# Attention over 1024 nodes: the products with the values in rows of four key tiles instead of two

## The diff under test

The burst of value products moves from behind every odd tile (two key tiles for four heads) to behind tiles 3 and 7 of a chunk (four key tiles in a row). The number and the order of the products are the same. The waits ahead of a chunk's first burst move from tile 1 to tile 3, with their counts lowered by two tiles, so that they ask for the same copies as before.

```diff
-                        if kt == 1:
-
-                            pe.wait_ge(low_copied, n)
-                            pe.wait_ge(high_copied, n + TRAIL - 1)
+                        if kt == 3:
+
+                            pe.wait_ge(low_copied, n - 2)
+                            pe.wait_ge(high_copied, n + TRAIL - 3)
                             pe.wait_ge(out_ready, r * CHUNKS + c + 1)
                             if c == 0:
                                 pe.wait_ge(v_copied, r + 1)
                             if c == 1:
                                 pe.wait_ge(v_loaded, 16 * (r + 1))
-                        if kt % 2:
-                            for pair_kt in (kt - 1, kt):
-                                values((c + 1) % 2, v_now if c else v_kept, pair_kt)
+                        if kt % 4 == 3:
+                            for four_kt in range(kt - 3, kt + 1):
+                                values((c + 1) % 2, v_now if c else v_kept, four_kt)
```

## The computation

```python
def L0(h, adj):      # h: (8, 1024, 384)
    q, k, v = split_heads(h @ Wq + bq), split_heads(h @ Wk + bk), split_heads(h @ Wv + bv)
    scores = q @ k.T / sqrt(32) + beta * adj
    scores = where(adj > 0, scores, -9e15)
    return softmax(scores) @ v
def L1(h, adj):
    q, k, v = h @ Wq.T, h @ Wk.T, h @ Wv.T + bv          # 12 heads
    a = q @ k.T * 384 ** -0.5 + adj                        # rows that are all zero give 0
    return (softmax(a) @ v) @ Wo.T + bo
h = maximum(layernorm(x), 0); x = x + L0(h, adj)
h = maximum(layernorm(x), 0); x = x + L1(h, adj)
```

## Baseline

| quantity | before |
|---|---|
| median of 3 runs | 4277.68 us (4274.27 to 4278.64) |
| profiled execution, time and span | 4277.04 us, span 4275.7 us |
| TensorE (PE) busy | 3970.6 us, 93% |
| VectorE (DVE) busy | 3384.2 us, 79% |
| ScalarE (ACT) busy | 3211.9 us, 75% |
| mean granted clock of TensorE | 0.968 of full speed |
| score products, line 813 | 1119.5 us busy |
| transposes, line 855 | 1642.6 us busy |
| products with the values, line 820 | 623.7 + 215.8 us busy |
| 700 to 740 us (attention, layer 0): PE, ACT, DVE busy | 40.00, 37.22, 33.98 us of 40 |

### Profiler output for the unedited kernel

One profiled execution on the slowest core, in us unless ns is written; L12 is line 12 of the kernel. 1 busy time (PEld: TensorE's weight loads), 2 busy tenths in 40 slices (PEclk: granted clock), 3 DMA queues, 4 the chain that ended last, 5 costly groups with the idle time before them and its releaser, 6 DMA issues. The chain is left out here.

```text
span 4275.7 us, 95995 instructions
## 1 busy us (share of the span) xinstructions
PE 3970.6 (93%) x32300; PEld 2901.5 (68%) x32300; DVE 3384.2 (79%) x6081; ACT 3211.9 (75%) x5862; POOL 373.9 (9%) x241
## 2 busy tenths in 40 slices
PE   7995989898989898999699989999999999999968
PEld 6884757575756666666488866676767667676758
DVE  7776888888888888888677768788878788787855
ACT  2223989898989898989522239898989899898951
POOL 0001020202020202020200000000000000000016
PEclk9997999999999999999799989999999999999989
DMA  5555243333333333334466763343343342524358
GB/s 196 227 230 193 72 116 81 107 90 99 93 94 96 91 97 90 97 91 106 153 246 260 274 206 96 92 106 105 93 117 89 99 123 65 135 72 116 97 165 287
DMA packets 217764, 562.41 MB, mean 132 GB/s; under 512 B 34753, under 2 KB 92513, under 8 KB 217601
## 3 DMA queue, kind: packets, MB, share of 16 engines
q1 hardware_dynamic: 204434, 505.85, 40.0%
q0 software_dynamic: 13168, 55.05, 3.8%
HBM read 384.06 MB, written 176.70 MB: 131 GB/s over the span
## 5 line engine op out<-in xcount | busy, mean ns | idle before, releaser
L627 ACT ACTIVATE rows_attend<-rows_attend,neg_max_attend 128x1024 f32<-128x1024 f32 x1538 | 1806.6, 1175 | 108.9 <-DVE neg_max_attend L703 93.3
L703 DVE CUSTOM_DVE_ANT_0 rows_attend<-s_ps_attend,bias_attend 128x1024 f32<-128x1024 f32 x1538 | 1855.6, 1216 | 31.6 <-issue 16.5
L855 PE MATMUL t_ps_attend<-ident_attend,rows_attend 128*128 128x128 f32 x12288 | 1642.6, 277 | 79.3 <-DVE probs_attend L492 39.5
L855 PEld LDWEIGHTS t_ps_attend<-ident_attend,rows_attend 128*128 128x128 f32 x12288 | 1382.3, 142 | 444.8 <-issue 222.5
L492 ACT COPY probs_attend<-t_ps_attend 128x512 f32<-128x512 f32 x2112 | 1191.6, 596 | 189.0 <-PE t_ps_attend L855 152.9
L813 PE MATMUL s_ps_attend<-k_st_attend,q_st_attend 128*128 128x512 f32 x3084 | 1119.5, 444 | 72.8 <-DVE neg_max_attend L703 68.0
L492 DVE COPY probs_attend<-t_ps_attend 128x512 f32<-128x512 f32 x966 | 666.6, 690 | 500.8 <-PE t_ps_attend L855 429.1
L813 PEld LDWEIGHTS s_ps_attend<-k_st_attend,q_st_attend 128*128 128x128 f32 x3084 | 469.0, 192 | 323.6 <-issue 287.7
L820 PE MATMUL o_ps_attend<-probs_attend,v_now_attend 128*32 128x256 f32 x9216 | 623.7, 389 | 0.0
L359 PE MATMUL qk_ps_project<-h_t_project,w_parts_project 128*128 128x512 f32 x1728 | 423.4, 400 | 0.0
L239 ACT ACTIVATE parts_project<-full_project 128x512 fp32r<-128x512 f32 x192 | 121.4, 632 | 357.8 <-DVE full_project L306 324.0
(11 more groups left out here) (58 smaller groups left out, 1941.0 us busy)
## 6 DMA issues: line engine op xcount, KB each, us to landing
q_st_attend<-q_parts SPq DMA_DIRECT2D x800, 128.0 KB, 3.1
k_st_attend<-k_parts SPq DMA_DIRECT2D x800, 128.0 KB, 3.5
q_parts<-parts_project SPq DMA_DIRECT2D x48, 1024.0 KB, 3.9
k_parts<-parts_project SPq DMA_DIRECT2D x48, 1024.0 KB, 3.9
bias_attend<-in_adj SPq DMA_DIRECT2D x40, 1024.0 KB, 5.2
adj_attend<-in_adj SPq DMA_DIRECT2D x32, 1024.0 KB, 5.3
x_project<-in_x POOLq DMA_DIRECT2D x18, 1536.0 KB, 7.4
v_now_attend<-v_rows SPq DMA_DIRECT2D x50, 512.0 KB, 3.3
```

The costliest lines, as they stand in the source:

```text
L627: nc.scalar.activation(rows[:, t % 4], rows[:, t % 4], ACT.Exp, bias=shift[:, t:t + 1], scale=-1.0, accum_out=row_sums[:, t // CT % 2, t % ...
L703: nc.vector.tensor_tensor_reduce(out=rows[:, t % 4], in0=s_ps[:, t % 2], in1=bias[:, qi], scale=-1.0, scalar=BIG, op0=ALU.add, op1=ALU.min ...
L855: last = nc.tensor.transpose(t_ps[:, half, k * P:(k + 1) * P], rows[:, t % 4, half * HALF + k * P:half * HALF + (k + 1) * P], ident[:])
```

## Expected

TensorE was taken to pace both attention stages. Waits of 1.3 us less a saving of 0.58 gave +0.7 us per 16.05 us chunk, about +134 us, lowered to +127 for layer 0's third groups: 4405 us, range 4300 to 4470.

## On the chip

Change in run time: +6.0%.

| | before | changed |
|---|---|---|
| median | 4276.81 us (4274.27 to 4278.64, 4 runs) | 4533.13 us (4531.82 to 4536.14, 4 runs) |
| ratio, 95% interval | | 1.0601 (1.0582 to 1.0619) |
| span of the profiled execution | 4275.7 us | 4530.5 us |
| TensorE busy | 3970.6 us | 3959.9 us |
| VectorE, ScalarE busy | 3384.2, 3211.9 us | 3400.3, 3180.6 us |

What follows compares the result with a forecast made beforehand.

Steps and rivals of the forecast that it cites:

- TensorE paces the plain groups before the change: Both attention stages: TensorE's groups start without gaps, busy 40.00 of 40 us from 700 to 740 us, ScalarE 37.22.
- The saving: TensorE's bursts: overlapping rounds and one entry fewer save 0.29 us per four tiles, 0.58 per chunk, at most about 110 us.
- The waits: Tiles without a burst: TensorE waits about 0.5 us in tiles 4 to 7, 0.8 in tiles 0 to 3, 1.3 per chunk.
- The strongest case for the other side: Long burst: ScalarE and VectorE keep enough work, no wait appears, saving stands, about 4180 us; chance of faster 0.12.
- Layer 0's third groups: Layer 0 attention: already held up by ScalarE, so the slowdown is a little less, +127 us instead of about +134.

## Afterwards

### Why the kernel got slower, and where the forecast fell short

**The main cause.** In the kernel before, a burst of products with the values (1.00 us of TensorE) lay in every two tiles. It hid two round trips between the engines. With bursts of 1.86 us at every fourth tile only, three tiles without one follow each other, and there TensorE waits for the round trips, while ScalarE and VectorE stand idle in the long burst. A plain chunk went from 16.05 to 17.53 us. Of layer 1's 96 chunks 80 grew by these 1.48 us, which makes 118 of the 133.7 us that the stage grew by; the other 16 lie where one graph follows another. In layer 0 it is 56 chunks and 83 of 122.0 us, and the others, its third groups and the chunks beside them, grew by about 1.0 us each. Together the two stages hold the step from 4277 to 4533 us. ScalarE's round trip is the first: transposes waited 275.8 us for its copies, against 36.0 us before. Behind it lies VectorE's: with ScalarE's exponentials moved into the burst, the transposes' waits for ScalarE fell to 31.9 us, those of the scores for VectorE rose from 79.7 to 255.3 us, and the time was 4448 us. With the copies of ScalarE cut from 512 to 128 columns the changed kernel took 4388 us, with VectorE's cut 4512 us, with both cut 4260 us: 145, 21 and 273 us back. Both cuts give more than the sum of each alone, since VectorE's chain shows only once ScalarE's is shorter: with VectorE's cut alone a plain chunk stayed at 17.5 us. The 77 us by which the changed kernel with both cuts stays above the kernel before with both cuts (4183 us) were not tried away; its trace shows shorter waits of the same two kinds and a burst of 1.87 us, no dearer than two short ones.

The forecast was slower, 4405 us, in a range of 4300 to 4470 us. The direction and the kind of cause were right; the measured 4533 us lies outside the range, and the step of 256 us is twice the 127 us forecast. Point by point:

**TensorE paces the plain groups before the change: nearly right.** With ScalarE's copies cut, the kernel before took 4207 us, 1.6% less. By the first and last scores layer 0 gained 47.3 us and layer 1 33.5 us; a larger fill by GpSimd in these kernels takes about 12 us of that away again. With both cut it took 4183 us. Much quicker engines beside TensorE gave 2%, and a plain chunk went from 16.05 to 15.77 and 15.68 us, so up to 0.37 us of each were small waits already.

**The saving, forecast as 0.58 us per chunk: right in kind, a little too small.** The burst of 32 records takes 1.86 us, where 1.92 was forecast (its rounds start 0.215 us apart by (1.86 - 1.00) / 4, not 0.23), and an entry of 0.21 us went (transposes take 1.00 us to the next start ahead of a burst, 0.79 ahead of scores). Twice 0.14 + 0.21 us are 0.70 us per chunk. Without its waits the changed chunk would take 17.53 - 2.28 = 15.25 us, 0.80 us under 16.05; the other 0.10 us are waits that a chunk had before. The Trainium skill, TensorEngine Tiling (Array Packing), Key Properties, says that changing the tiling mode drains TensorE. The trace agrees in that transposes take 0.21 us more to the next start ahead of a burst of 32-column products than ahead of scores; the drain itself isn't seen in it.

**The waits, forecast as 1.3 us per chunk: this is the step that failed.** They are 2.28 us: 1.30 us in the first half of a chunk, where 0.8 was forecast, and 0.98 in the second, where it was 0.5. TensorE does stand still in both halves, for ScalarE's copies, as foreseen; the size of the round trip was wrong. The forecast gave only the sums of its hand count. Its terms were not written down; as its author recounts them, they priced the round trip by engine time alone: the low half as ready 0.40 us after the transposes start, half of the 0.79 us between starts, and the copy as free for TensorE almost at its end. The trace of the changed kernel in tiles 4 to 6 of a chunk (TensorE, then ScalarE):

```profile
650.56 1.04 PE L855 MATMUL t_ps_attend<-ident_attend,rows_attend 128*128 128x128 f32 x8
...
654.03 1.07 PE L855 MATMUL t_ps_attend<-ident_attend,rows_attend 128*128 128x128 f32 x8 [0.57 <-ACT probs_attend L492]
```

```profile
651.20 1.08 ACT L492 COPY probs_attend<-t_ps_attend 128x512 f32<-128x512 f32 x2 [0.97 <-PE t_ps_attend L855]
652.16 1.16 ACT L627 ACTIVATE rows_attend<-rows_attend,neg_max_attend 128x1024 f32<-128x1024 f32 x1
...
653.30 0.59 ACT L492 COPY probs_attend<-t_ps_attend 128x512 f32<-128x512 f32 x1
```

From the transposes' start to the copy it is 0.64 us, two copies take 0.96, the exponential 1.14, the next copy 0.59, and 0.14 us pass until the transposes two tiles on start: 3.47 us. With 0.40 for the first term and nothing for the last it would be 3.09 us. That is 0.38 us short, twice per chunk, and makes up 0.8 of the missing 1.0 us; where the other 0.2 us lie was not taken apart. VectorE has no part in it, as a plain chunk stayed at 17.5 us with VectorE's copies cut. TensorE needs 2 x 1.37 = 2.74 us for these two tiles; in the kernel before, with a burst among them, it needed about 3.96 us, so that the 3.47 us didn't show. The Trainium skill, Perfetto Trace Analysis, Tensor Engine Instruction, says that the profiler computes the end of a matmul, and that its semaphore is raised only once PSUM has acknowledged the writes. The 0.64 us here agrees with that, though the trace can't part it into its pieces.

**The round trip through VectorE: not seen.** The forecast looked at ScalarE's bank only. VectorE's chain (copy of a high half, reading of scores, next scores) takes 2.96 us against TensorE's 2.16. In the change as it stands it costs little: cutting VectorE's copies alone gave 21 us. But it is why moving ScalarE's exponentials alone brought only 85 of the 256 us back.

**The strongest case for the other side, that both engines keep enough work in hand over the long burst, was false.** ScalarE idled 494.8 us before its copies for transposes, against 152.9 us before the change, and VectorE 294.5 us for scores, against 15.1 us.

**Layer 0's third groups: discounted a little, as they should be.** These are the groups in which ScalarE and VectorE also prepare the next graph's mask and bias; ScalarE already held them up, and the forecast took 7 us off for it. Layer 0 grew by 122.0 us and layer 1, which has no such groups, by 133.7 us.

### What to carry to other kernels

Work of the pacing engine that stands between two hand-overs is also their cover. Before lumping it together, measure each round trip from start to start, through every engine that it passes, and compare it with the pacing engine's shortest way between the same two instructions, not with the other engines' busy shares. When a wait is taken away and the time comes back only in part, look for a second chain that the first one hid, and cut both at once.

### What the runs showed of the hardware

- A hand-over of four transposes takes far longer than their share of TensorE's time: 0.64 us from the start of the transposes to the start of ScalarE's copy, where the starts of eight transposes and of the next scores are 0.79 us apart. Back, from the end of ScalarE's copy to TensorE's next start, it is 0.14 us (653.89 to 654.03); from the end of VectorE's read of the accumulator it was 0.06 us (645.38 to 645.44).
- Products of 32 columns for four heads each take 0.39 us, but rounds of four start 0.215 us apart; a burst costs 1.00 us for 16 records and 1.86 us for 32.
- With a chunk of 17.53 us in place of 16.05 and its idle times of up to 0.84 us, TensorE kept its clock: the mean granted clock was 0.969 of full speed against 0.968.
